# One attention megakernel: the order of steps and of semaphore waits written anew

### What does this kernel compute?

```python
def _mha(xq, xkv, wq, bq, wk, bk, wv, bv, wo, bo, mask):      # 16 heads of 8
    score = jnp.einsum('bhqd,bhkd->bhqk', q, k) / jnp.sqrt(jnp.float32(Hd))
    score = jnp.where(mask == 0, -jnp.inf, score)
    attn = jax.nn.softmax(score, axis=-1)
    ctx = jnp.einsum('bhqk,bhkd->bhqd', attn, v)
    return ctx.transpose(0, 2, 1, 3).reshape(Bq, Sq, D) @ wo + bo
...
x = _L0_xattn_ref(x, ctx, mask0, mask1, ...)   # a0 (self), a1 (cross), feed-forward, layer norms
x = _L1_xattn_ref(x, ctx, ...)                 # a2 (causal), a3, with key lengths counted from zeros
x = _L2_xattn_ref(x, ctx, ctx, ...)            # linear attention: encoder on ctx, decoder on x
x = _L3_xattn_ref(x, ctx, ...)                 # a4 (self), a5 (cross), then top-2 of 8 experts
```

### What does the change do?

- The list is written anew. Steps move within each attention (and around it); nothing is computed that was not before. In `a0` and `a4` the first maxima tiles come before the stacking of the second group of heads. `room1`, a fill of one stack by ScalarE, becomes the first step.
- VectorE's constants `V[0]` and `select_k` are made after its part of the step `x` (its half of the transposed first input), and `select_k` before `V[0]`.
- Where a step waits for several things, the wait for its data is emitted ahead of those for the free bank, the weights or constants, on TensorE, VectorE and, in one place, ScalarE. In a few places (the maxima, `lin_q`, `lin_out`) it is the reverse.

```diff
-load0 load1 x a0q a0ql a0k a0qs0 mb a0ks0 a0ks1 room1 a0m0/0 a0w a0m0/1 a0qs1 a0m0/2 a0m0/3 a0m1/0 a0s0 a0m1/1 c
+room1 load0 load1 x a0q a0ql a0k a0qs0 mb a0ks0 a0m0/0 a0m0/1 a0ks1 a0m0/2 a0m0/3 a0s0 a0qs1 masks a0m1/0 a0m1/1 a0n0
...
-ffdu p10 ffd n10s n10 f10 n11s a5w n11 q3 a4q p4 a4ql a4k a4qs0 a4ks0 a4qs1 a4m0/0 a4m0/1 a4m0/2 a4ks1 a4m0/3 a4s0
+a4q a4ql a4k a4qs0 a4ks0 a4m0/0 a4m0/1 a4m0/2 a4ks1 a4qs1 a4m0/3 a4m1/0 a4m1/1 a4s0 a4n0 a4m1/2 a4w a4e0/0 a4m1/3 a4s1
...
 turn (TensorE)
-                    banks = halves(st)
                     for t in range(TT):
                         if kind == "norm":
                             pe.wait_ge(sem[f"normed{s}"], by[st.after[1]].base.get(f"normed{s}", 0) + t + 1)
                         elif kind == "affine":
                             pe.wait_ge(sem["summed"], st.own["summed"] - TT + t + 1)
+                        if t == 0:
+                            banks = halves(st)
...
 queries (TensorE)
-                    bank, w = wide(st.w), weights(st.weight)
                     for t in range(TT):
                         turned_half(st, t)
+                        if t == 0:
+                            bank, w = wide(st.w), weights(st.weight)
...
 stack (TensorE)
-                    pe.wait_ge(selects_q if q else selects_k, 1)
-                    bank = wide(st.w)
                     for part in range(3):
                         pe.wait_ge(sem[names[part]], (low if part else made).end[names[part]])
+                        if part == 0:
+                            bank = wide(st.w)
+                            pe.wait_ge(selects_q if q else selects_k, 1)
...
 out_turn (TensorE)
-                    banks = halves(st)
                     for t in range(TT):
                         pe.wait_ge(sem[st.of], st.own[st.of] - (TT - t - 1) * (st.of == "out_scaled"))
+                        if t == 0:
+                            banks = halves(st)
...
 VectorE
-                link(dve.memset(V[0][:, :, :], 0.0))
-                dve.memset(v_heads(V[0], HD), 1.0) \
-                   .then_inc(v0_filled, 1)
-                dve.wait_ge(selects_cleared, 1)
-                dve.wait_ge(identity_made, 2)
-                for part, blocks in enumerate(K_BLOCKS):
...
+                def first_constants():
+                    dve.wait_ge(selects_cleared, 1)
+                    dve.wait_ge(identity_made, 2)
+                    for part, blocks in enumerate(K_BLOCKS):
...
+                    link(dve.memset(V[0][:, :, :], 0.0))
+                    dve.memset(v_heads(V[0], HD), 1.0) \
+                       .then_inc(v0_filled, 1)
...
+                    if st.name == "x":
+                        first_constants()
```

More of the change, by code:

```diff
@@ L528 @@
-a5e1/0 a5m3/2 a5n2 a5e1/1 a5m3/3 a5v0 a5s3 a5e1/2 a5n3 a5e1/3 a5e2/0 a5e2/1 a5v1 a5e2/2 a5e2/3 a5r0 a5e3/0 a5e3/1
-a5e3/2 a5e3/3 a5v2 a5v3 a5r1 o5t o5 n14s n14 h3 mix0 r g mix1 gt mix2 bias mix3 mix4 mix5 mix6 mix7 mix8 store
+room1 load0 load1 x a0q a0ql a0k a0qs0 mb a0ks0 a0m0/0 a0m0/1 a0ks1 a0m0/2 a0m0/3 a0s0 a0qs1 masks a0m1/0 a0m1/1 a0n0
+a0m1/2 a0e0/0 a0m1/3 a0e0/1 a0m2/0 a0w c a0m2/1 a0e0/2 a0m2/2 a0m2/3 a0s1 a0m3/0 a0n1 a0e0/3 a0s2 a0m3/1 a0e1/0 a0m3/2
+a0n2 a0m3/3 a0e1/1 a0v0 a0s3 room2 a0n3 a0e2/0 a0e2/1 a1k a0e2/2 a0e1/2 a0e1/3 mn a0e2/3 a0e3/0 a0e3/1 a0v1 a0e3/2
@@ new lines @@
+a0e3/3 a0r0 a0v2 a0v3 p0 a1ks0 a0r1 o0t o0 n0s a1w n0 h1 a1ks1 a1q a1ql a1qs0 a1qs1 a1m0/0 a1m0/1 a1m0/2 a1m0/3 a1s0
+room3 a3w a1m1/0 a1m1/1 a1m1/2 a1n0 a1m1/3 a1e0/0 a1m2/0 a1e0/1 a1m2/1 a1e0/2 a1s1 a1e0/3 a1m2/2 a1n1 a1m2/3 a1s2 f0
+a1m3/0 a1e1/0 a1m3/1 a1e1/1 a1m3/2 a1n2 a1e1/2 a1m3/3 a1e1/3 a1v0 a1e2/0 a1s3 a1n3 a1e2/1 a1v1 n12s n12 a1e2/2 a3k
+a1r0 a1e3/0 a1e2/3 a1e3/1 a1e3/2 a1e3/3 a1v2 a1v3 a1r1 o1t o1 n1s n1 f1 h2 cc ff0u ff0 k3 n2s n2 x1 a2q a2ql a2k a2l
+a2qs0 a2ks0 a2qs1 a2m0/0 a2m0/1 f2 a2m0/2 a2ks1 a2m0/3 a2s0 a2w a2m1/0 a2m1/1 m0 e0 a2m1/2 a2n0 a2m1/3 a2e0/0 a2e0/1
@@ new lines @@
+a2e0/2 a2m2/0 a2m2/1 a2m2/2 a2s1 a2n1 a2m2/3 lek a2s2 a2e1/0 a2e1/1 a2m3/0 a2m3/1 a2n2 a2m3/2 a2e0/3 a2m3/3 a2z a2s3
+a2e1/2 a2e1/3 a2v0 a2n3 a2e2/0 a2e2/1 leq a2e2/2 a2e2/3 a2v1 a2e3/0 a2e3/1 a2e3/2 a2r0 a2e3/3 a2v2 a2v3 a2r1 z0 n3s n3
+lekv y1 a3q nz a3ql m1 a3x a3l a3qs0 a3ks0 leo a3m0/0 a3ks1 p6 a3y let a3m0/1 a3m0/2 a3m0/3 a3qs1 le a3s0 f3 a3m1/0
+a3m1/1 a3m1/2 a3n0 a3m1/3 a3e0/0 a3m2/0 a3e0/1 a3m2/1 a3s1 a3m2/2 a3e0/2 a3m2/3 a3n1 a3m3/0 a3s2 a3e0/3 a3m3/1 a3e1/0
+a3m3/2 n6s a3n2 a3e1/1 a3m3/3 a3e1/2 a3s3 a3v0 a3e1/3 n6 a3n3 a3e2/0 f6 a3e2/1 a3e2/2 e1 a3v1 a3e2/3 a3z a3e3/0 a5k
@@ new lines @@
+a3e3/1 a3e3/2 a3e3/3 a3v2 a3r0 a3v3 a3r1 z1 n4s n4 ffeu y2 f4 ff1u p1 ff1 n5s a5ks0 n5 x2 lsk lsq a5ks1 lskv f5 p7 lso
+ffe n7s lst n7 ls f7 n8s n8 f8 e2 d0 lck lcq p9 lckv lco lct lc n9s n9 f9 d1 ffdu ffd a5w p10 n10s n10 f10 n11s n11 q3
+a4q a4ql a4k a4qs0 a4ks0 a4m0/0 a4m0/1 a4m0/2 a4ks1 a4qs1 a4m0/3 a4m1/0 a4m1/1 a4s0 a4n0 a4m1/2 a4w a4e0/0 a4m1/3 a4s1
+a4e0/1 a4m2/0 a4m2/1 a4m2/2 a4e0/2 a4n1 a4e0/3 a4m2/3 a4m3/0 a4e1/0 a4e1/1 a4s2 a4m3/1 a4m3/2 a4n2 p4 a4m3/3 a4e1/2
+a4e1/3 a4v0 a4s3 a4n3 a4e2/0 a4e2/1 a4e2/2 a4v1 a4e2/3 a4e3/0 a4r0 a4e3/1 a4e3/2 a4e3/3 a4v2 a4v3 a4r1 o4t o4 n13s n13
@@ L530 @@
+q4 a5q a5ql a5qs0 a5qs1 a5m0/0 a5m0/1 a5m0/2 a5m0/3 a5m1/0 a5m1/1 a5s0 a5m1/2 a5n0 a5m1/3 p5 a5s1 a5e0/0 a5m2/0 a5e0/1
+a5m2/1 a5e0/2 a5m2/2 a5n1 a5m2/3 a5e0/3 a5e1/0 a5s2 a5m3/0 a5e1/1 a5m3/1 a5m3/2 a5n2 a5m3/3 a5e1/2 a5e1/3 a5s3 a5v0
+a5n3 a5e2/0 a5e2/1 a5e2/2 a5v1 a5e2/3 a5e3/0 a5e3/1 a5r0 a5e3/2 a5e3/3 a5v2 a5v3 a5r1 o5t o5 n14s n14 h3 mix0 r g mix1
+gt mix2 bias mix3 mix4 mix5 mix6 mix7 mix8 store
 """.split()
@@ L1086, in maxima @@
                     k, n = st.k, st.base.get("stile", 0)
+                    tile_last = st.g >= PICKED_GROUPS or st.g and by[f"{st.attn}k"].s
+                    if tile_last:
+                        pe.wait_ge(sem["stile"], n - MAX_BANKS + 1)
                     if st.g < PICKED_GROUPS and k == 0:
@@ L1089, in maxima @@
                         odd = "q_odd_by_dve" if stacked.on == "both" else "q_odd"
+                        pe.wait_ge(sem["k_picked"], by[f"{st.attn}ks{st.g}"].end["k_picked"])
+                        pe.wait_ge(sem[odd], stacked.end[odd])
                         pe.wait_ge(sem["q_even"], stacked.end["q_even"])
-                        pe.wait_ge(sem[odd], stacked.end[odd])
-                        pe.wait_ge(sem["k_picked"], by[f"{st.attn}ks{st.g}"].end["k_picked"])
                     if st.g == PICKED_GROUPS and k == 0:
@@ L1102, in maxima @@
                         pe.wait_ge(sem["rest_masked"], st.g - PICKED_GROUPS + 1)
-                    if n >= MAX_BANKS:
+                    if n >= MAX_BANKS and not tile_last:
                         pe.wait_ge(sem["stile"], n - MAX_BANKS + 1)
@@ L1121, in exps @@
                     query, key = stacks_of(st, 128)
+                    if n >= EXP_BANKS:
+                        pe.wait_ge(sem["prob"], n - EXP_BANKS + 1)
                     if st.mask in (0, 1) and g == 0 and st.k == 0:
                         pe.wait_ge(sem["mask_turned"], by["masks"].end["mask_turned"])
-                    if n >= EXP_BANKS:
-                        pe.wait_ge(sem["prob"], n - EXP_BANKS + 1)
                     j = st.k
@@ L1227, in out_product @@
                     if not st.acc:
-                        banks = halves(st)
                         for t in range(TT):
                             turned_half(st, t)
+                            if t == 0:
+                                banks, w = halves(st), weights(st.wo)
                             half_done(st, t, pe.matmul(banks[t][:, half_slice(t)], OF[st.s][:, half_slice(t)],
-                                                       weights(st.wo), start=True, stop=True))
+                                                       w, start=True, stop=True))
                         return
@@ L1240, in out_product, with chunk @@
                         turned_half(st, t)
+                        if t == 0:
+                            w = weights(st.wo)
                         half_done(st, t, pe.matmul(banks[t][:, half_slice(t)], OF[0][:, half_slice(t)],
-                                                   weights(st.wo), start=False, stop=True, skip_group_check=True))
-                def chunk(st, bank, w, src, c):
+                                                   w, start=False, stop=True, skip_group_check=True))
+                def chunk(st, bank, w, src, c, also):
                     if c:
+                        also()
                         return pe.matmul(bank[:, 0:T], w, src[:, :], start=True, stop=True)
@@ L1256, in up, with free @@
                     src = {"XT": XT[0], "ET": ET}[st.x]
[L1257 to L1263, removed]
-                def down(st):
+                    def free(c):
+                        if c == 0:
+                            weights(st.w1)
+                        if st.s:
+                            wide(st.w + c)
+                        else:
```

(70 more changed lines are left out.)

### Where does the old version spend its time?

How to read it: one execution, slowest core, us unless ns; L and a number is a source line. 1 busy time by engine, 2 the same in 40 slices (tenths; PEclk the granted TensorE clock), 3 DMA queues, 4 the chain that set the end, 5 groups by cost and what they waited for, 6 DMA issues and landing times. The chain is left out here.

```text
span 273.0 us, 5228 instructions; the slowest of 8 cores (271.5 to 273.0 us)
## 1 busy us (share of the span) xinstructions
PE 236.4 (87%) x1817; PEld 151.6 (56%) x1817; DVE 160.3 (59%) x559; ACT 123.1 (45%) x262; POOL 49.3 (18%) x123
## 2 busy tenths in 40 slices
PE   6779988899989999677988797997988889899996
PEld 3545454554565875353544464544644454479995
DVE  6796447955438946789455575457924693352111
ACT  4666614475236472132752202134681357555552
POOL 7821020321430100401113421230101110110000
PEclk9999999999999999998999999999999999999999
DMA  6250795501002500050010000002500100000000
GB/s 145 58 132 1 222 296 157 162 1 32 0 0 47 152 20 0 18 158 11 3 25 6 2 0 0 2 1 49 166 1 2 27 2 4 0 4 0 2 0 19
DMA packets 10225, 13.15 MB, mean 48 GB/s; under 512 B 1120, under 2 KB 7384, under 8 KB 10072
## 3 DMA queue, kind: packets, MB, share of 16 engines
q1 hardware_dynamic: 10056, 12.79, 16.7%
q10 hardware_dynamic: 144, 0.04, 0.1%
HBM read 10.27 MB, written 0.13 MB: 38 GB/s over the span
## 5 line engine op out<-in xcount | busy, mean ns | idle before, releaser
L1505 ACT ACTIVATE P<-ST 128x512 f32<-128x512 f32 (+1 forms) x96 | 51.5, 588 | 22.8 <-PE ST L1156 14.8
L947 PE MATMUL SA<-max_pick,identb 128*128 128x512 bf16 x124 | 31.0, 379 | 0.0
L2032 DVE TENSOR_REDUCE NEG<-SA 128x2 f32<-128x512 f32 x48 | 29.6, 682 | 1.4 <-PE SA L1110 1.2
L1197 PE MATMUL W<-P,V 128*32 128x256 f32 (+1 forms) x384 | 24.1, 375 | 1.9 <-ACT P L1505 1.1
L1647 POOL TENSOR_TENSOR RS<-MV,minus_half 128x2 f32<-128x2 f32 x15 | 10.6, 707 | 78.8 <-DVE MV L1838 78.8
L2028 DVE CUSTOM_DVE_ANT_0 HB<-SA,mask_q 128x256 f32<-128x256 f32 x64 | 22.5, 417 | 0.5 <-PE SA L1110 0.4
L2038 DVE COPY OG<-W 128x256 f32<-128x256 f32 x12 | 5.1, 424 | 27.0 <-PE W L1197 27.0
L1575 ACT ACTIVATE HB<-ST,COL 128x256 f32<-128x256 f32 x32 | 15.0, 473 | 12.7 <-PE ST L1247 11.8
L1110 PE MATMUL SA<-PK,PQ 128*128 128x256 bf16 (+1 forms) x96 | 15.8, 268 | 5.5 <-DVE PK L2010 1.8
L1682 POOL TENSOR_SCALAR HL<-NEG 128x8 bf16<-128x8 f32 x24 | 5.7, 236 | 80.2 <-DVE NEG L2032 41.8
L1483 ACT ACTIVATE PQ<-W,ones_row 64x512 bf16<-64x512 f32 x20 | 13.6, 682 | 13.3 <-PE W L1054 13.1
(11 more groups left out here) (294 smaller groups left out, 441.2 us busy)
## 6 DMA issues: line engine op xcount, KB each, us to landing
EXPERT<-in_expert_mats SPq DMA_DIRECT2D x8, 512.0 KB, 5.4
ROW<-in_rows SPq DMA_DIRECT2D x1, 1796.0 KB
SQ<-Q SPq DMA_DIRECT2D x36, 32.0 KB
MAT<-in_mats SPq DMA_DIRECT2D x2, 512.0 KB, 12.1
MAT<-in_mats SPq DMA_DIRECT2D x1, 768.0 KB, 13.1
MAT<-in_mats SPq DMA_DIRECT2D x1, 704.0 KB, 5.3
SK<-K SPq DMA_DIRECT2D x18, 32.0 KB
MAT<-in_mats SPq DMA_DIRECT2D x1, 516.0 KB, 13.8
```

The costliest lines, as they stand in the source:

```text
L947: pe.matmul(SA[0][:, :], identb[:, :], max_pick[:, :, :].rearrange("p j c -> p (j c)"), start=True, stop=True)
L1197: last = pe.matmul(bank[32 * j:32 * j + 32, first:SEQ], v[:, kt, at:at + PV_ROWS], P[:, *probs(g, j, kt * SEQ, SEQ - first)], start=(kt == ...
L1505: act.activation(P[:, *probs(st.g, st.k, 0, used)], ST[n % EXP_BANKS][:, 0:used], ACT.Exp, scale=ATTN_SCALE).then_inc(sem["prob"], 1)
L2032: ins = dve.tensor_reduce(dst, tile, AX.X, ALU.max)
```

### How fast was the old version?

| | |
|---|---|
| time, median of 3 | 275.05 us (275.01 to 275.49) |
| the profiled execution's own time | 274.78 us |
| its span on the slowest core | 273.0 us (all cores: 271.5 to 273.0) |
| TensorE (PE) busy | 236.4 us, 87% |
| VectorE (DVE) busy | 160.3 us, 59% |
| ScalarE (ACT) busy | 123.1 us, 45% |
| GpSimd (POOL) busy | 49.3 us, 18% |
| idle of POOL ahead of its L1647, for DVE L1838 | 78.8 us |

### What was expected?

It took chains of hand-overs between TensorE, VectorE and ScalarE, and VectorE's row maxima inside attentions, as the bound; 0.8 + 0.7 + 1.5 = 3.0 us off 275.05 gave 272.0 us, range 269.8 to 274.4.

### What happened to the run time?

The edit saved 2.5% of the run time.

The changed kernel takes 268.25 us (median of 4 runs, 267.2 to 269.05). Against runs of the kernel before on the same chip the ratio is 0.9746, with a 95% interval of 0.9695 to 0.9796. The forecast was 272.0 us, in a range from 269.8. A fourth run of the kernel before took 290.6 us in the chip's slower state and is left out.

What follows compares the result with a forecast made beforehand.

Steps and rivals of the forecast that it cites:

- VectorE's constants behind the first transpose: Start of a0: second half of queries follows at about 5.9 instead of 6.51, about 0.6 us; earlier first maxima perhaps 0.2.
- a4's first maxima tile ahead of the second queries' stacking: Attention a4: with the maxima tile first, VectorE's run of maxima begins 0.7 us sooner.
- the data's wait first: Some 35 chain hand-overs: about 0.06 us won at each if order is the cause; 2.1 us at most, 1.5 counted.
- The forecast slower outcome: Same 35 places: waits behind the data's wait are paid afterwards, 2.1 us lost; about 276.0 us with start delay; slower 0.12.
- ScalarE's first fill: Kernel start: a fill of about a microsecond could delay ScalarE's half of the first transpose and eat the start's gain.
- the price of the new list: Reordered steps: about 0.2 us for earlier first maxima in a0 and 0.7 us for a4's earlier maxima.

### Why was the prediction wrong?

The direction was right and the size was not: 3.0 us were forecast, 6.8 measured. **The main cause of the measured gain is the new list of steps: alone, with the old waits, it took the kernel from 275.01 to 269.79 us, 5.5 us by the ratio 0.98. It works by where blocks stand in TensorE's and VectorE's rows inside the attentions: products with values, a side layer norm, second stacks.** The waits, with the new place of VectorE's constants, add the rest: alone, with the old list, they brought 3.0 us (1.1%, interval 0.7 to 1.5%), and behind the new list about 1.5 (ratio 0.9746 against 0.98). Added up over stretches on undisturbed cores it is 5.2 us for the list, 2.3 for the waits and constants, and 7.1 for both; the two gain about 0.4 us twice, in the first attention, a0.

Point by point:

- *The prediction said: VectorE's constants behind the first transpose free the second half of the queries, and every later step of a0 hangs on it, 0.6 us and 0.2 more for earlier maxima.* That a0 hangs on its head is right: with the second keys' stacking put back ahead of the maxima, a0's output was turned 24.8 us after the first maximum on every core, whether that came at 11.77 or at 12.29. The 0.8 us were near too: the first maximum came at 11.50 us instead of 12.52 and the last 0.6 earlier (23.81 for 24.37), as an eviction of stacked keys now stands inside VectorE's run. The shares were the other way round. With the constants still ahead and only the list new, the first maximum already came at 11.70; the constants and waits added 0.3 at most, and 0.1 us to the stretch (36.4 to 36.3); with the old list they won 0.5 there (37.9 to 37.4).
- *What it left out in a0:* the tail. From the last maximum to the turn of the output it took 13.6 us before and 12.5 after, and as much (12.6) with the new list alone. Products with values used to stand on TensorE ahead of the last scores, and ScalarE stood 0.98 and 1.32 us for these; now it stands once, 0.83 us. The order of the products does this: with them moved ahead of the last scores again (nearer to the exponentials that they need than in the kernel before; one place in a4, another stretch, was moved too) a0 took 38.1 us instead of 36.3, and ScalarE stood 1.90 and 1.05 us. How much of the tail's 1.1 us in the measured change is theirs was not taken apart.
- *It said: a4's first maxima tile ahead of the second queries' stacking gives 0.7 us.* Right, slightly large: with that step put back a4 took 26.3 us instead of 25.7, 0.6 us.
- *It said: the data's wait first gives 0.06 us at each of some 35 hand-overs, 2.1 us at most and 1.5 counted.* Right in mechanism and near in size. The hand-over to the queries of q3 takes 0.11 us with the old waits and 0.05 with the new ones under the same list. Feed-forwards and linear attention, where the list brings nothing, fell from 34.7 to 33.9 us. With the constants' place the waits won 1.5 to 1.9 us behind the new list; how many hand-overs make this up was not counted. The forecast slower outcome, that waits behind the data's wait are paid after the data, did not show. Nor did ScalarE's first fill delay the start: its half of the transpose started at 5.13 instead of 4.19, and the queries still ran at 5.50. The Trainium skill says in "Advanced Engine Details and Errata", section "Sequencer Loop", that further instructions can be read and queued while a control instruction runs. Whether that is what hides the waits, no run here shows.
- **The step that failed** is the price of the new list, 0.9 us: 0.2 for a0's maxima and 0.7 for a4, where the list alone brought 5.2 to 5.5. The forecast read the list only at the start of a0 and of a4, and put the rest at nothing without a reason. Left out were a3 (34.8 to 33.0 us with the list alone), a5 (24.6 to 23.9), a1 (27.4 to 27.0) and the tail of a0 (13.6 to 12.6). In a3 one pair of steps is enough: with the encoder's layer norm moved back between the maxima, and nothing else, a3 took 34.4 instead of 32.6 us on a core at full clock, and TensorE stood 2.04 us for the bank that the norm was still reading. The kernel before had the same stop: the turn of the second group's maxima came at 129.36 us, 2.7 after they were split, behind the same norm.

Which steps make the 0.7 us of a5 and the 0.4 us of a1 stays open; neither was taken apart. The profile of the kernel before held a warning: 22.8 us of ScalarE's idle time stood ahead of its exponentials, nearly all released by TensorE's scores. On a core at full clock it was 21.8 us, with the new list alone 13.1, and with the new waits alone 21.8 again.

### What carries over to other kernels?

Where several engines walk one list, the first thing to read is not where a stage starts but what stands in each in-order engine ahead of the work that the stage's last engine is idle for; two blocks of 1.07 us ahead of the scores that were wanted next cost 1.8 us here. A step of a side stream that holds a shared bank belongs where no step of the main chain is planned onto that bank next. Where a step waits for several things, putting the wait that ends last first won 0.06 us at a hand-over, which counts only in chains with dozens of them. And a delay has to be followed on one core, from its cause to the end of the stage: a first maximum taken from one core and an end taken from another do not belong together, as the cores differ by as much as the effect (11.77 to 12.29 us here).

### What did the runs show beside?

The granted clock falls in single cores and can hide a change. In the changed kernel the stretch from y1 to y2 takes 32.6 us on cores 0, 2, 3 and 6 and 33.8 to 33.9 on cores 1, 4, 5 and 7, at the same instructions. Windows of core 0 and then core 5 (us, busy us and counts of PE, PEld, DVE, ACT, POOL, then the granted clock, the DMA share and GB/s):

```profile
0.00:20.00 20.00, 15.90 (x94) 9.39 (x94) 15.94 (x69) 11.38 (x23) 12.26 (x41) 1.00 0.46 113
...
120.00:130.00 10.00, 9.14 (x76) 5.37 (x77) 9.79 (x22) 5.94 (x12) 3.85 (x11) 1.00 0.07 26
```

```profile
0.00:20.00 20.00, 14.83 (x83) 8.74 (x84) 14.46 (x61) 10.14 (x19) 11.81 (x39) 0.91 0.47 114
...
120.00:130.00 10.00, 8.31 (x53) 5.20 (x52) 9.11 (x17) 5.29 (x11) 2.71 (x8) 0.83 0.20 74
```

A mean of 0.83 of the full 2.4 GHz over 10 us means that part of it ran at 1.2 GHz, and it goes with 1.2 us in a3; 0.91 over the first 20 us goes with 1.3 to 1.9 us in a0 (cores 5 to 7: 37.9 to 38.2 us, the others 36.3 to 36.6). Not every late core is the clock's: with the new list alone, cores 3 and 6 were 0.8 us late at a0's output at the full clock, and already so at the first maximum (12.5 instead of 11.7 us); why was not looked into. The kernel before had the dip in a3 too, on cores 2 to 5 (36.0 against 34.8 us), but none in a0. What TensorE did ahead of the one in a3, on every core: it was busy 7.2 to 8.3 of the 10 us from 110 to 120, at full clock, and the four cores that fell are not told from the others by it. Since the time is that of the slowest core, 268.25 us still holds such dips, and comparisons of a few tenths of a per cent have to be made per stretch on cores at full clock.
